# A convolution block kernel: two products of TensorE placed elsewhere among the convolution blocks, and the splitting of a chunk dealt out over four slots

### What is the reference?

```python
# layer 0: bias, up-sampling by 2 with a 12 x 12 filter, leaky ReLU, down-sampling with a 12 x 12 filter
x = _L0_conv_ref(x, bias, up_filter, dn_filter)
# layer 1, a NAFNet block
y = ln2d(x, ln1_w, ln1_b)             # mean and variance over each image's rows and columns
y = pw(y, pw1_w, pw1_b)               # 1x1 convolution, 64 -> 128
y = dwconv3(y, dw_w, dw_b)            # 3x3 depthwise
y = simple_gate(y)                    # first half of the channels times the second
s = y.mean(axis=(2, 3), keepdims=True)
w = jax.nn.sigmoid(pw(s, sca_w, sca_b))   # the attention of the channels
y = pw(y * w, pw2_w, pw2_b)
x = x + beta1 * y
y2 = simple_gate(pw(ln2d(x, ln2_w, ln2_b), pw3_w, pw3_b))
return x + beta2 * pw(y2, pw4_w, pw4_b)
```

### What does the change do?

- The attention product (`sca`) moves from behind block 0's matmuls to between the low part and the high part of block 0.
- The bias product of layer 3 (`b3`) moves from ahead of block 12 to behind it; on VectorE the sum that reads it moves to slot 12, behind the block's gate, and the weights of pw3 are scaled and split without waiting for it. The count of `w3_ready` is 4 per batch in place of 3.
- VectorE casts one half of a chunk in its first slot and the other in its second, in place of both in the first; GpSimd makes one piece in each of the four slots, in place of 1, 1, 2, 0.

```diff
@@ -350,7 +350,7 @@
         LN1_AT = FFN_AT + TAIL - 4
         SPLIT_AT = SLOTS - BLOCKS
         PIECES = ((0, 0, 5), (0, 5, PART_ROWS), (1, 0, 5), (1, 5, PART_ROWS))
-        PIECE_AT = ((0,), (1,), (2, 3), ())
+        PIECE_AT = ((0,), (1,), (2,), (3,))
         CONV_BANKS = (bank[0], bank[1], bank[2], bank[7])
         spare = bank[5]
 
@@ -817,7 +817,7 @@
             by_rank(pe, separable, general)
 
 
-            def conv_block(b, i):
+            def conv_block(b, i, between):
                 c, j = i // BLOCKS, i % BLOCKS
                 slot, q, n = c % 2, b * CHUNKS + c, b * SLOTS + i
                 if j == 0:
@@ -837,6 +837,7 @@
                             nc.tensor.matmul(CONV_BANKS[(i + half) % 4][:, :], w_lo[lanes, t, :],
                                              window(lanes, half, t), start=(t == 0), stop=False,
                                              skip_group_check=True)
+                between()
                 acc = CONV_BANKS[i % 4]
 
                 nc.tensor.matmul(acc[:, :].rearrange("p (r w) -> p r w", w=W)[:, :, 0:W:W - 1],
@@ -896,6 +897,19 @@
                 for i in range(SLOTS):
                     if tail and i == LN2_AT + 2:
                         swap_stats(b - 1)
+                    def between():
+                        if tail and i == 0:
+
+                            pe.wait_ge(gtot_ready, b)
+                            if not (isinstance(b, int) and b == 1):
+                                pe.wait_ge(gate2_ready, (b - 1) * TAIL)
+                            nc.tensor.matmul(spare[:, 4:5], wsca[:, :], gtot[:, :], start=True,
+                                             stop=True).then_inc(sca_done, 1)
+
+                    if conv:
+                        conv_block(b, i, between)
+                    else:
+                        between()
                     if tail and i == LN2_AT + 3:
 
                         pe.wait_ge(ln2_ready, b)
@@ -903,15 +917,6 @@
                             mm = nc.tensor.matmul(spare[:, 8 + o:9 + o], wbd3[:, o, :], ln2ab[:, 1:2],
                                                   start=True, stop=True)
                         mm.then_inc(b3_done, 1)
-                    if conv:
-                        conv_block(b, i)
-                    if tail and i == 0:
-
-                        pe.wait_ge(gtot_ready, b)
-                        if not (isinstance(b, int) and b == 1):
-                            pe.wait_ge(gate2_ready, (b - 1) * TAIL)
-                        nc.tensor.matmul(spare[:, 4:5], wsca[:, :], gtot[:, :], start=True,
-                                         stop=True).then_inc(sca_done, 1)
                     if tail and PW2_AT <= i < LN2_AT:
                         if i == PW2_AT:
                             pe.wait_ge(w2_ready, b)
@@ -922,7 +927,7 @@
                         swap_first(1, EARLY, B)
                     if tail and FFN_AT <= i < FFN_AT + TAIL + 2:
                         if i == FFN_AT:
-                            pe.wait_ge(w3_ready, 3 * b)
+                            pe.wait_ge(w3_ready, 4 * b)
                         ffn_block(b - 1, i - FFN_AT)
 
             each_batch(pe, batch)
@@ -1362,23 +1367,22 @@
                 link(nc.vector.tensor_tensor(ab[:, 1:2], lnt[:, 6:7], col[:, b_:b_ + 1], ALU.add))
                 dve.sem_inc(ln2_ready, 1)
 
-            def split_chunk(b, c):
+            def split_half(b, c, half):
 
                 slot, q = c % 2, b * CHUNKS + c
                 if not (isinstance(b, int) and b == 0 and c < 2):
                     dve.wait_ge(conv_done, (q - 1) * BLOCKS)
-                if c == 0:
+                if c == 0 and half == 0:
 
                     nc.vector.memset(split[:, slot, 0, :].bitcast(F32), 0.0)
-                if c == CHUNKS - 1:
+                if c == CHUNKS - 1 and half == 1:
 
                     nc.vector.memset(split[:, slot, 2 * PART_ROWS - 1, :].bitcast(F32), 0.0)
                 dve.wait_ge(chunk_normed, q + 1)
-                for half in range(2):
-                    lo, hi = part_rows(c, half)
-                    nc.vector.tensor_copy(split[:, slot, half * PART_ROWS + lo:half * PART_ROWS + hi, 1:W + 1],
-                                          rawc[:, slot, half * HALF_ROWS + lo:half * HALF_ROWS + hi, :]
-                                          ).then_inc(split_hi, 1)
+                lo, hi = part_rows(c, half)
+                nc.vector.tensor_copy(split[:, slot, half * PART_ROWS + lo:half * PART_ROWS + hi, 1:W + 1],
+                                      rawc[:, slot, half * HALF_ROWS + lo:half * HALF_ROWS + hi, :]
+                                      ).then_inc(split_hi, 1)
 
             def gate_block(b, i, tail):
                 n = b * SLOTS + i
@@ -1436,7 +1440,8 @@
             coefs_first(0, 0, EARLY)
             use_first(0)
             dve.wait_ge(pads_zeroed, 1)
-            split_chunk(0, 0)
+            for half in range(2):
+                split_half(0, 0, half)
 
             def batch(b, conv, tail, nxt):
                 for i in range(SLOTS):
@@ -1444,8 +1449,8 @@
                         gate_ffn(b - 1, i - FFN_AT - 1)
                     following = (b, i // BLOCKS + 1) if i < SPLIT_AT else (b + 1, 0)
                     if conv and i < SPLIT_AT or nxt and i >= SPLIT_AT:
-                        if i % BLOCKS == 0:
-                            split_chunk(*following)
+                        if i % BLOCKS < 2:
+                            split_half(*following, i % BLOCKS)
                     if tail and i == 0:
                         dve.wait_ge(attn_ready, b)
                         nc.vector.tensor_scalar(wbd2_b[:, :], wbd2[:, :], attn[:, :], None,
@@ -1466,15 +1471,17 @@
                     if tail and i == LN2_AT + 1:
                         norm_coefs(b - 1)
                     if tail and i == LN2_AT + 2:
-                        nc.vector.tensor_scalar(w3_rows_b[:, :], w3_rows[:, :], ln2ab[:, 0:1], None, ALU.mult)
+                        nc.vector.tensor_scalar(w3_rows_b[:, :], w3_rows[:, :], ln2ab[:, 0:1], None,
+                                                ALU.mult).then_inc(w3_ready, 1)
+                        dve.wait_ge(w3_ready, 4 * b - 3)
+                        nc.vector.tensor_copy(w3_part[:, 0, :], w3_rows_b[:, :]).then_inc(w3_ready, 1)
+                        dve.wait_ge(w3_ready, 4 * b - 2)
+                        nc.vector.tensor_tensor(w3_part[:, 1, :], w3_rows_b[:, :], w3_part[:, 0, :],
+                                                ALU.subtract).then_inc(w3_ready, 1)
+                    if tail and i == LN2_AT + 3:
                         dve.wait_ge(b3_done, b)
                         nc.vector.tensor_tensor(bias3[:, :], spare[:, 8:10], col[:, PW3B1:PW3B2 + 1],
                                                 ALU.add).then_inc(w3_ready, 1)
-                        dve.wait_ge(w3_ready, 3 * b - 2)
-                        nc.vector.tensor_copy(w3_part[:, 0, :], w3_rows_b[:, :]).then_inc(w3_ready, 1)
-                        dve.wait_ge(w3_ready, 3 * b - 1)
-                        nc.vector.tensor_tensor(w3_part[:, 1, :], w3_rows_b[:, :], w3_part[:, 0, :],
-                                                ALU.subtract).then_inc(w3_ready, 1)
                     if tail and 0 <= i - FFN_AT - 2 < TAIL:
                         add_ffn(b - 1, i - FFN_AT - 2)
                     if nxt and i == LN1_AT:
```

### Where does the old version spend its time?

One profiled execution on the slowest core, in us unless ns is written; L12 is line 12 of the kernel. 1 busy time (PEld: TensorE's weight loads), 2 busy tenths in 40 slices (PEclk: granted clock), 3 DMA queues, 4 the chain that ended last, 5 costly groups with the idle time before them and its releaser, 6 DMA issues.

```text
span 4268.4 us, 129656 instructions
## 1 busy us (share of the span) xinstructions
PE 4089.7 (96%) x49344; PEld 3153.3 (74%) x49344; DVE 2998.0 (70%) x5336; ACT 2170.3 (51%) x3270; POOL 1407.0 (33%) x1125
## 2 busy tenths in 40 slices
PE   5999999999999997999999999999999999999995
PEld 4999999999999997766666666666666666666662
DVE  7778888888888887566666666666666666666666
ACT  2555555555555553344644644654654554564554
POOL 3111111111111111444443543444443443444441
PEclk7999999999999998999999999999999999999998
DMA  1344444444444443835435535534634534544632
GB/s 42 84 121 124 125 125 125 125 124 125 125 125 125 125 125 98 192 84 129 116 89 134 126 84 122 137 87 109 144 84 115 134 91 108 137 99 98 142 83 69
DMA packets 366300, 486.27 MB, mean 114 GB/s; under 512 B 30048, under 2 KB 292448, under 8 KB 341600
## 3 DMA queue, kind: packets, MB, share of 16 engines
q1 hardware_dynamic: 362928, 484.73, 45.9%
q10 hardware_dynamic: 3248, 0.24, 0.1%
HBM read 350.65 MB, written 134.22 MB: 114 GB/s over the span
## 4 chain that ended last, share of the span: by engine, by line
PE 87%; DVE 6%; ACT 3%; issue 3%; POOL 1%; ACTq 0%; DMA 0%; DVEq 0%; SPq 0%; POOLq 0%
PE bank L853 22%; PE bank L682 19%; PE bank L837 13%; PE bank L674 11%; PE bank L667 8%; PE bank L872 5%; PE bank L890 5%; PE bank L881 4%; DVE gate L1419 1%; PE bank L842 1%; ACT t_gate L1036 1%; DVE split L1379 1%; ACT t_out L1041 1%; DVE t_out L1131 1%; ACT t_gate L1013 1%
## 5 line engine op out<-in xcount | busy, mean ns | idle before, releaser
L853 PE MATMUL bank<-split,w_hi 128*128 128x512 f32 x4608 | 1209.1, 407 | 0.0
L628 POOL TENSOR_TENSOR split<-rawc,split 64x640 fp32r<-64x640 f32 (+1 forms) x512 | 785.4, 1534 | 819.6 <-DVE split L1379 781.1
L853 PEld LDWEIGHTS bank<-split,w_hi 128*128 128x128 f32 x4608 | 833.9, 190 | 189.5 <-issue 19.5
L968 ACT ACTIVATE res<-bank 128x512 f32<-128x512 f32 x1024 | 556.2, 595 | 802.5 <-PE bank L674 802.5
L1390 DVE SCALAR_TENSOR_TENSOR gate<-bank,col_o,t_gate 64x512 f32<-64x512 f32 x512 | 380.7, 744 | 823.7 <-ACT t_gate L1013 765.9
L682 PE MATMUL bank<-t_out,res 128*64 128x68 f32 x24576 | 844.1, 225 | 2.5 <-DVE res L1205 2.5
L674 PE MATMUL bank<-t_out,res 64*128 64x134 f32 x8192 | 835.4, 281 | 3.2 <-DVE res L1187 3.2
L1013 ACT ACTIVATE t_gate<-bank,col_o 64x512 f32<-64x512 f32 x512 | 350.2, 684 | 949.3 <-PE bank L853 944.6
L682 PEld LDWEIGHTS bank<-t_out,res 128*64 128x64 f32 x24576 | 771.3, 137 | 68.3 <-DVE res L1205 2.8
L1187 DVE TENSOR_TENSOR res<-res,bank 128x512 f32<-128x512 f32 x1024 | 658.2, 684 | 197.9 <-ACT res L968 184.1
L674 PEld LDWEIGHTS bank<-t_out,res 64*128 64x128 f32 x8192 | 734.0, 187 | 3.7 <-DVE res L1187 3.6
(11 more groups left out here) (140 smaller groups left out, 3233.9 us busy)
## 6 DMA issues: line engine op xcount, KB each, us to landing
rawc<-l_out SPq DMA_DIRECT2D x192, 576.0 KB, 7.5
res<-in_x SPq DMA_DIRECT2D x256, 256.0 KB, 3.0
l_out<-res SPq DMA_DIRECT2D x256, 256.0 KB, 2.3
stage<-l_out SPq DMA_DIRECT2D x512, 128.0 KB, 2.9
res<-l_out SPq DMA_DIRECT2D x128, 512.0 KB, 6.8
out_y<-t_out SPq DMA_DIRECT2D x256, 256.0 KB, 3.1
rawc<-l_out SPq DMA_DIRECT2D x64, 544.0 KB, 7.2
stage<-in_L_conv_pw_w ACTq DMA_DIRECT2D x4, 32.0 KB, 3.2
```

Source lines behind the costliest of these rows:

```text
L628: pool.tensor_tensor(low, rawc[lanes, slot, half * HALF_ROWS + lo:half * HALF_ROWS + hi, :], low, ALU.subtract).then_inc(split_done, 1)
L853: mm = nc.tensor.matmul(acc[:, :], w_hi[:, t, :], window(slice(0, P), i % 2, t), start=False, stop=(t == 8), skip_group_check=True)
L968: nc.scalar.activation(z[:, par, c, :, :].rearrange("p m u -> p (m u)"), bank[(1, 5)[par] + c][:, :], ACT.Copy, scale=SLOPE).then_inc(z_sc ...
```

### How fast was the old version?

| what | value |
|---|---|
| time, median of 3 | 4270.76 us (4270.22 to 4274.79) |
| the profiled execution's own time | 4270.2 us |
| its span | 4268.4 us |
| mean granted clock of TensorE | 0.988 |
| TensorE busy | 4089.7 us (96%) |
| VectorE, ScalarE, GpSimd busy | 70%, 51%, 33% |
| chain that ended last | PE 87%, DVE 6%, ACT 3%, issue 3%, POOL 1% |

### What happened to the run time?

New time over old: 1.0584, so slower.

The changed kernel takes 4523.86 us (median, 4515.08 to 4530.14) against 4272.77 us (4270.22 to 4278.54) for the kernel before in the same comparison: ratio 1.0584, 95% interval 1.056 to 1.0609, slower by 251 us. The forecast had the side right and the size wrong: 4405 us, with 4445 as its upper bound.

What follows compares the result with a forecast made beforehand. The prediction took TensorE to set the time, busy nearly without a gap in batches holding both a convolution and a tail. Sum: 4270.8 + 186 - 20 - 30 = 4407; forecast 4405 us, range 4365 to 4445, slower by over 0.2%: 0.90.

Steps and rivals of the forecast that it cites:

- The new wait of TensorE: Slots 16, 20, 24, 28: piece 3 behind low x2 delays TensorE's next chunk; 12.4 us a batch, times 15: +186 us.
- The term that failed: TensorE's waits: each counts in full between two of its matmuls, once per batch, in 15 batches; no cost behind it counted.
- The bias product, forecast -20 us: Layer 3, ahead of block 12: 23.6 us in 16 waits, last batch keeps about 3.4; behind the block: -20 us.
- The other small waits, forecast -30 us: One half cast per slot: VectorE reaches gates earlier, removing most of 30.5 us gate wait; -30 us with small GpSimd waits.
- The attention product, forecast 0 to +5 us: Block 0: ScalarE asks for it only after the block's own gate, so moving it gives nothing; 0 to +5 us.

### Why the side was right and the size wrong

The main cause of the measured outcome is that GpSimd makes the fourth piece of a chunk behind the low part of x2, which waits for ScalarE's high part of it, and TensorE may not start the chunk before: it waits 60 times, 180.6 us, and in 45 of these waits its clock falls, which costs another 119 us. With GpSimd's pieces dealt out 1, 1, 2, 0 as before and all the rest of the change kept, the kernel took 4221.0 us, 53 us less than before; with only the new dealing put into the kernel before it took 4573.8 us, 299 us more. With one piece per slot kept but piece 3 ahead of the low part of x2, it took 4219.5 us.

- **The new wait of TensorE.** The forecast read from the kernel before that low x2 ends after TensorE starts the next chunk, added a piece of 1.47 us, and came to waits of 3.1, 3.9, 3.8 and 1.6 us at slots 16, 20, 24 and 28, 186 us in all. Measured in one batch: 3.18, 3.81, 3.68 and 1.35 us; over the kernel 180.6 us in 60 waits. The mechanism and the size were right, the size to 3%. Left out was only that the low part otherwise begins 0.16 us before the matmuls ahead of it end, about 10 us over the 60 waits.
- **The term that failed: what a wait costs behind itself.** The forecast counted a wait as its length alone; its words were that "a wait counts in full if it stands between two of its matmuls". But over the 4.2 us behind a wait of 3.81 us the granted clock was 0.50, and from the low part's start to pw4 took 7.10 us where 4.46 us is usual: 2.6 us more, two thirds of the wait on top of it. Against the same kernel with the pieces put back, the low part's matmuls were busy 86.0 us longer (688.0 against 602.0) and the high part's 32.8 us (1241.7 against 1208.9), together 119 us, or 2.6 us for each of the 45 long waits. Behind every one of the 45 the low part took 3.3 to 4.2 us, in place of 2.3. No such term stood in the sum. That it is the clock, and not the traffic that starts when the pieces are done, was shown by giving TensorE 2.84 us of useless matmuls in each of these 45 waits: the low part behind all of them was back at 2.4 us, at a clock of 1.00 where it was read, with the traffic as before, and the kernel took 4444.6 us in place of 4523.9.
- **The bias product, forecast -20 us.** Its wait fell from 23.6 to 3.4 us, and what is left is the last batch's. Right. But here too the forecast counted the wait alone. In the kernel before, the low part behind this wait took 3.9 us in place of 2.4 in 2 of 15 batches. In the kernel before with only the pieces dealt out anew it took 3.8 to 3.9 us in 13 of 15. In the changed kernel, where the product stands behind the block, it took 2.4 us in all.
- **The other small waits, forecast -30 us.** The waits of pw3 for the gate fell by 10.5 us and those for low x2 went (14.4 us). That is 25 us, less than forecast; the wait for the scaled pw2 weights, which was not expected to move, fell by 11 us and made up for it. No run has the cast by halves alone; with it and the bias product's new place the wait for the gate was 19.1 us, so these two bring it, as forecast. All gains together were forecast as 50 us and came to 53 us.
- **The attention product, forecast 0 to +5 us.** ScalarE takes it only after block 0's own gate. With the product put back behind block 0 (and the pieces as before) the kernel took 4214.4 us (4211.3 to 4222.5), with it early 4221.0 us (4218.4 to 4223.5): the move gains nothing, and may cost the few us that were forecast.

The sum as it should have been: 180.6 for the waits, 10 for the overlap lost at them, 119 for the clock, 53 off for the gains, 257 us. Measured were 251 us between the medians, and 260 us between the profiled executions, from which the terms are read.

The Trainium skill bears on the failed term: "TensorE: Matmul & The Clock Gate", "Loop structure matters more than you think", warns that behind a long wait the next matmuls run at the lower clock. The traces agree for the waits of 3.2 to 3.8 us.

Shorter waits went both ways. At slot 28, where the low part stands right behind a wait of 1.35 us, it took 2.39 us. Behind the 1.34 us before the bias product, whose four small matmuls stand between the wait and the low part, it took 3.8 us in most batches of one kernel and 2.4 us in most of another. So the length of a wait alone did not decide it.

### What carries over to other kernels?

Dealing work out evenly over the steps of an in-order engine puts each share behind whatever stands ahead of it in the program; ask for every share what its predecessor waits for (here an activation behind a 2.3 us norm on another engine) and who is waiting at the end, and put what is ready ahead of what is not. When a new wait of several microseconds appears on a TensorE that is otherwise busy, price it as the wait plus the matmuls behind it at the lower clock: here 3.2 to 3.8 us of wait brought 2.6 us more, and even a wait of 1.34 us brought 1.4 to 1.5 us more in some batches. A changed mean duration of unchanged matmuls is the line in the profile by which that is seen.

### What did the runs show of the hardware that was not expected?

- **A few more matmuls in a long loop made its batches start late.** Two kernels had useless matmuls added to TensorE's loop: 9 of float32, which the profile counts as 18, or 36. They moved 142 and 143 instruction packets on one queue, 2.33 and 2.34 MB, where the kernel before moved 34 and 0.56. With 36 the first low part of a batch came 2.2 to 4.5 us late at each of the loop's 12 returns to its start (42.6 us in all, 35.2 of them for nothing that the profile shows); with 9 it came 1.3 to 2.6 us late at 9 of them (19.8 us). The extra 1.78 MB over the 13 passes of the loop are 137 KB a pass. The Trainium skill, "Runtime: NRT & Kernel Launch", "Instruction fetch mechanics", gives TensorE's instruction memory as 128 KiB, filled in blocks of 16 KiB; the extra packets, 16.3 KB each, agree with the block. That the loop of before just fits and the longer one is fetched anew on each pass is an inference from this; no run here tried other lengths.
- **A small VectorE operation ended only when GpSimd's piece had ended.** Scaling the pw2 weights (128 x 128) took 1066 ns in the median in the kernel before, and 287 ns with the cast by halves and the pieces as before. First the kernel before, then that one, each with the GpSimd piece that ran when the scaling began:

```profile
2921.06 1.92 POOL L628 TENSOR_TENSOR split<-rawc,split 64x640 fp32r<-64x640 f32 x1 [11.07 <-DVE split L1379]
2921.84 1.22 DVE L1451 TENSOR_SCALAR wbd_b<-wbd,attn 128x128 f32<-128x128 f32 x1
...
2896.45 1.42 POOL L628 TENSOR_TENSOR split<-rawc,split 64x640 fp32r<-64x640 f32 x1 [10.39 <-DVE split L1383]
2897.82 0.29 DVE L1456 TENSOR_SCALAR wbd_b<-wbd,attn 128x128 f32<-128x128 f32 x1 [1.46 <-ACT attn L1069]
```

  In the kernel before, 15 of the 16 scalings ended 0.08 us after the end of a GpSimd piece, whether that made them 0.98 or 1.43 us long; the 16th had no piece beside it and took 0.29 us. With the cast by halves and the attention product behind block 0, 13 of 16 did so too, at 0.45 to 0.99 us. So it is the piece that held the scaling. With the cast by halves the piece took 1.42 us in place of 1.92, without the second half of the cast beside it, and with the product early too it began 0.4 us earlier against the scaling and was nearly done when that began. This goes with the 11 us that TensorE waited less for these weights.
